# Scores of eight heads as two row tiles of 32 partitions, keys spread once per batch

**Profile.** How to read it: one execution, slowest core, us unless ns; L and a number is a source line. 1 busy time by engine, 2 the same in 40 slices (tenths; PEclk the granted TensorE clock), 3 DMA queues, 4 the chain that set the end, 5 groups by cost and what they waited for, 6 DMA issues and landing times.

```text
span 4216.7 us, 87546 instructions
## 1 busy us (share of the span) xinstructions
PE 4112.9 (98%) x32576; PEld 2922.2 (69%) x32576; DVE 2716.3 (64%) x5914; ACT 2733.6 (65%) x4850; POOL 1597.5 (38%) x1316
## 2 busy tenths in 40 slices
PE   7999999999999999999999999999999999999998
PEld 4666677776667777777766767777776666777775
DVE  7766555567776655556787765655677776555565
ACT  4677766556667776655666777665566677666555
POOL 4444322234553432124455433223344543321233
PEclk9999999999999999999999999999999999999999
DMA  1000011000000001110000000101000000011000
GB/s 60 1 3 23 13 43 39 33 29 1 17 9 3 23 13 42 41 41 19 10 9 9 3 23 23 43 31 41 19 10 10 9 3 23 24 41 41 31 14 9
DMA packets 52621, 92.60 MB, mean 22 GB/s; under 512 B 11817, under 2 KB 35313, under 8 KB 51953
## 3 DMA queue, kind: packets, MB, share of 16 engines
q1 hardware_dynamic: 52208, 87.01, 6.3%
HBM read 82.80 MB, written 4.19 MB: 21 GB/s over the span
## 4 chain that ended last, share of the span: by engine, by line
PE 87%; DVE 6%; ACT 3%; DMA 1%; POOL 1%; issue 1%; SPq 0%; POOLq 0%; ACTq 0%; DVEq 0%
PE ps L952 19%; PE ps L965 14%; PE ps L1034 11%; PE ps L1042 10%; PE ps L977 8%; PE ps L985 3%; PE ps L926 3%; PE ps L997 2%; PE ps L955 2%; PE ps L935 2%; PE ps L910 2%; PE ps L1002 1%; PE ps L1091 1%; PE ps L1061 1%; DVE mx L1342 1%
## 5 line engine op out<-in xcount | busy, mean ns | idle before, releaser
L1531 POOL TENSOR_TENSOR kx<-kT,k_sb 128x616 f32<-128x616 f32 (+1 forms) x704 | 1038.4, 1475 | 1191.9 <-PE ps L952 621.5
L952 PE MATMUL ps<-kx,qT 128*128 128x308 f32 (+1 forms) x2816 | 1067.7, 488 | 16.4 <-DVE pr L1348 7.1
L1342 DVE TENSOR_REDUCE mx<-ps 128x8 f32<-128x616 f32 (+1 forms) x704 | 671.7, 954 | 603.8 <-PE ps L952 341.5
L1190 ACT ACTIVATE pt<-ps 77x512 f32<-77x512 f32 (+1 forms) x1408 | 776.3, 591 | 268.1 <-PE ps L965 265.3
L1181 ACT ACTIVATE pr<-pr 128x616 f32<-128x616 f32 (+1 forms) x704 | 588.0, 837 | 359.5 <-DVE pr L1348 354.7
L965 PE MATMUL ps<-k_sb,pr 128*77 128x128 f32 (+1 forms) x5632 | 783.9, 277 | 2.4 <-ACT og L1199 1.5
L965 PEld LDWEIGHTS ps<-k_sb,pr 128*77 128x77 f32 (+1 forms) x5632 | 630.8, 145 | 168.7 <-issue 141.8
L1348 DVE TENSOR_TENSOR pr<-ps,mx 128x616 f32<-128x616 f32 (+1 forms) x704 | 671.5, 954 | 24.2
L952 PEld LDWEIGHTS ps<-kx,qT 128*128 128x128 f32 x2816 | 477.7, 190 | 253.0 <-issue 174.9
L1034 PE MATMUL ps<-hT,ew 128*128 128x512 f32 x1024 | 452.4, 594 | 3.7 <-DMA ew<-weights 3.6
L977 PE MATMUL ps<-pt,v 77*16 77x128 f32 (+2 forms) x11264 | 428.5, 275 | 2.7 <-ACT pt L1190 2.7
(11 more groups left out here) (168 smaller groups left out, 5076.9 us busy)
## 6 DMA issues: line engine op xcount, KB each, us to landing
ew<-weights SPq DMA_DIRECT2D x128, 512.0 KB, 4.7
x<-x SPq DMA_DIRECT2D x16, 256.0 KB, 3.2
out<-xh SPq DMA_DIRECT2D x16, 256.0 KB, 2.4
cT<-ctx_cols SPq DMA_DIRECT2D x16, 154.0 KB, 3.2
qT<-mask_pairs SPq DMA_DIRECT2D x16, 154.0 KB, 3.3
kx<-ctx_rows SPq DMA_DIRECT2D x16, 154.0 KB
w_sb<-weights SPq DMA_DIRECT2D x1, 1542.0 KB, 7.5
w_sb<-weights SPq DMA_DIRECT2D x1, 1280.0 KB
```

The costliest lines, as they stand in the source:

```text
L952: i = mm(o, qT[s][:, b * L:(b + 1) * L], k[:, 4 * j * keys:4 * (j + 1) * keys], start=True, stop=mask is None)
L1190: go_act(pt[s][0:keys, q % 2, :], p[0:keys, :], ACT.Copy).then_inc(probsT_ready.sem, 1)
L1342: link(v_.tensor_reduce(m, tile, AX.X, ALU.max, negate=True))
L1531: tell(pool, g_.tensor_tensor(dst, kT[s][:, b * keys:(b + 1) * keys].unsqueeze(1).broadcast_to([128, 8, keys]), masks.unsqueeze(2).broadca ...
```

**Old kernel.**

| | before |
|---|---|
| median of 3 runs | 4222.94 us (4222.19 to 4223.15) |
| profiled execution: its time, its span | 4218.46 us, 4216.7 us |
| TensorE matmul busy | 4112.9 us (98%), granted clock 0.998 of full |
| VectorE, ScalarE, GpSimd busy | 2716.3 (64%), 2733.6 (65%), 1597.5 us (38%) |
| chain that ended last, by engine | TensorE 87%, VectorE 6%, ScalarE 3% |
| score matmuls (L952) | 1067.7 us busy, 18.7% of the chain |
| GpSimd spreading keys (L1531) | 1038.4 us busy |
| longest wait of score matmuls for VectorE / for spread keys | 7.1 us / 0.8 us in the whole run |

**Reference program.**

```python
scores = jnp.einsum('bhqd,bhkd->bhqk', q, k) / jnp.sqrt(jnp.float32(dh))   # then a mask in three of the six
attn = jax.nn.softmax(scores, axis=-1)
out = jnp.einsum('bhqk,bhkd->bhqd', attn, v)
out = out.transpose(0, 2, 1, 3).reshape(q_in.shape[0], q_in.shape[1], D) @ out_w.T + out_b
```

**Change tried.** The score matmuls of a unit no longer contract over 128 partitions. Four heads lie in a block of 32 partitions (64 in the attention with 8 heads), and one matmul takes only that block of queries and keys; the second matmul takes the next block, into the neighbouring bank. Zeros are now needed only between the four heads of a block, so one spread per batch, with four copies, serves both units of a batch; it was one spread of eight copies per unit. A stream's buffer then holds four batches of spread keys. Both masks of a unit go ahead of both score matmuls. A small table of head positions is made once at the start. The durations in the model are replaced, any two neighbouring banks can be taken for scores, and priorities and phases were searched anew. The core of the diff (other replaced durations and waits that only follow the new names are left out):

```diff
         if n < len(units):
-            out += [("spread", a, s, *units[n]), ("scores", a, s, *units[n])]
+            if not units[n][1]:
+                out.append(("spread", a, s, units[n][0]))
+            out.append(("scores", a, s, *units[n]))
         if 3 <= n and units[n - 3][1] == t.halves - 1:
...
     if kind == "spread":
-        return [(G, 1.93 if t.own else 1.25)]
+        return [(G, 0.08 + 0.00178 * 4 * keys)]
     if kind == "scores":
-        mask = 0.0 if t.mask is None else 0.3 + 0.0034 * keys
-        return [(P, pe(4 * keys, 2) + mask), (V, 2.55 if t.own else 1.7), (A, act(8 * keys))]
+        mask = 0.0 if t.mask is None else 2 * (0.02 + 0.0004 * 4 * keys)
+        return [(P, 0.25 + 0.00195 * 4 * keys + mask), (V, 2.52 if t.own else 1.67), (A, act(8 * keys, 0.5))]
...
-        n = units.index(args[2:])
-        return ([(None, (t.project, a, s, "k"), None)]
+        return [(None, (t.project, a, s, "k"), None)]
...
-            option = min(banks_of(step), key=lambda o: max(bank_free[b] for b in o))
-            clear = max(bank_free[b] for b in option)
-            if clear == FOREVER:
+            free_now = [bank_free[b] + HOP <= t for b in range(8)] + [False]
+
+            def cost(o):
+                clear = max(bank_free[b] for b in o)
+                beside = sum(free_now[b - 1] + free_now[b + 1] for b in o)
+                return max(clear + HOP, t), beside, -sum(bank_free[b] for b in o)
+            option = min(banks_of(step), key=cost)
+            if max(bank_free[b] for b in option) == FOREVER:
                 return None
-            t = max(t, clear + HOP)
+            t = cost(option)[0]
...
-LEAD = 2.64378649
-PHASES = (0, 0.270197968, 0.113519094, 0.191236723)
-STAY = 60.9002828
-EAGER = {"load": -0.2, "values": 0.4, "bias": 3.4, "spread": -17.7, "scores": 0.1, "turn_out": 0.3,
-         "bias_mlp": -2.6, "hidden": 11.7, "mlp": 24.1, "context": 2.5, "fetch": -0.7, "route": 13,
-         "gates": 0.6, "up": 0.5, "down": -0.3, "step_size": 3.9, "step_size2": -1.1, "decay_in": -1.4,
-         "pairs": 12.7, "z": 1.7, "rows": 0.1, "gate_norm": 2.4, "mamba_out": 0.1, "store": 9}
-ANY = [(b,) for b in (7, 6, 5, 4, 3, 2, 1, 0)]
-BANKS = {"scores": [(0, 1), (2, 3), (4, 5), (6, 7)], "rope": [(4, 5), (6, 7), (0, 1), (2, 3)]}
...
+ONE = [(b,) for b in range(8)]
+TWO = [(b, b + 1) for b in range(7)]
+
+
 def banks_of(step):
-    return BANKS.get(step[0]) or (ANY if step[0] in WITH_PSUM else None)
+
+    return TWO if step[0] in ("rope", "scores") else ONE if step[0] in WITH_PSUM else None
...
+        in_tiles = sb("in_tiles", [128, 8])
+        in_tile = {16: in_tiles[:, 0:4], 8: in_tiles[:, 4:8]}
...
+        spread_keys = Ring([t.rearrange("p (b k) -> p b k", b=NB) for t in flat_kx])
...
                     a, s, b, h = args
                     t, keys = of_attention(a)
-                    pe.wait_ge(*keys_spread(a, s, b, h))
-                    first = b == 0 and h == 0
-                    if first:
+                    pe.wait_ge(*keys_spread(a, s, b))
+                    if b == 0:
                         pe.wait_ge(*(rope_ready if t.rope else proj_ready)(a, s, "q"))
                     mask = {"causal": causal16, "keys": mk16[:], "pairs": mp16[s][:, b, :], None: None}[t.mask]
-                    if first and t.mask == "pairs":
+                    if b == 0 and t.mask == "pairs":
                         pe.wait_ge(*mask_ready(s))
-                    k = kx[s][:, pl.slot(step, 2), :]
-                    for j in range(2):
-                        o = bank(pl, step, j)[:, 0:4 * keys]
-                        i = mm(o, qT[s][:, b * L:(b + 1) * L], k[:, 4 * j * keys:4 * (j + 1) * keys],
-                               start=True, stop=mask is None)
-                        if mask is not None:
-                            i = mm(o.rearrange("p (h k) -> p h k", h=4), ident16,
-                                   mask.unsqueeze(1).broadcast_to([128, 4, keys]), start=False, stop=True)
+                    tiles = t.heads // 4
+                    outs = [bank(pl, step, j)[:, 0:4 * keys] for j in range(2)]
+                    if mask is not None:
+                        for o in outs:
+                            mm(o.rearrange("p (h k) -> p h k", h=4), ident16,
+                               mask.unsqueeze(1).broadcast_to([128, 4, keys]), start=True, stop=False)
+                    high = 128 // tiles
+                    for j, o in enumerate(outs):
+                        r = slice(high * (2 * h + j), high * (2 * h + j + 1))
+                        i = mm(o, qT[s][r, b * L:(b + 1) * L], spread_keys[s][r, pl.slot(("spread", a, s, b), NB), 0:4 * keys],
+                               start=mask is None, stop=True)
                     i.then_inc(scores_made.sem, 1)
...
+            for heads in (16, 8):
+                link(nc.vector.tensor_reduce(in_tile[heads], K(f"heads{heads}").rearrange("p (g j) -> p j g", j=4), AX.X,
+                                             ALU.add))
...
-                    a, s, b, h = args
+                    a, s, b = args
                     t, keys = of_attention(a)
-                    if b == 0 and h == 0:
+                    if b == 0:
                         pool.wait_ge(*(rope_ready if t.rope else proj_ready)(a, s, "k"))
-                    old = pl.earlier(step, 2)
+                    old = pl.earlier(step, NB)
                     if old:
-                        pool.wait_ge(*scores_made(*old[1:]))
-                    dst = kx[s][:, pl.slot(step, 2), 0:8 * keys].rearrange("p (h k) -> p h k", h=8)
-                    masks = K("heads16")[:, 8 * h:8 * h + 8] if t.heads == 16 else K("heads8")
+                        pool.wait_ge(*scores_made(*old[1:], ATT[old[1]].halves - 1))
                     tell(pool, g_.tensor_tensor(
-                        dst, kT[s][:, b * keys:(b + 1) * keys].unsqueeze(1).broadcast_to([128, 8, keys]),
-                        masks.unsqueeze(2).broadcast_to([128, 8, keys]), ALU.mult), keys_spread, *args)
+                        spread_keys[s][:, pl.slot(step, NB), 0:4 * keys].rearrange("p (h k) -> p h k", h=4),
+                        kT[s][:, b * keys:(b + 1) * keys].unsqueeze(1).broadcast_to([128, 4, keys]),
+                        in_tile[t.heads].unsqueeze(2).broadcast_to([128, 4, keys]), ALU.mult), keys_spread, *args)
                 elif kind == "decay_in":
 
                     s, b = args
```

More of the change, by code:

```diff
@@ L200, in act @@
 def act(n, bias=0.0):
-    return 0.165 + 0.00086 * n + 0.1 * bias
+    return 0.06 + 0.00082 * n + 0.1 * bias
 def parts(step):
@@ L218, in parts @@
     if kind == "stats":
-        return [(V, 0.45 * NB + 0.5), (G, 1.25)]
+        return [(V, 1.9 if step[1] == NORM_RMS else 1.6), (G, 1.25)]
     if kind == "apply":
-        return [(A, 0.28 * NB)]
+        return [(A, 1.18 if step[1] == NORM_RMS else 1.55)]
     if kind == "norm":
-        return [(P, 0.11 * NB), (A, act(n, 1.0))]
+        return [(P, 0.11 * NB), (A, act(n, 1.2))]
     if kind == "final":
-        return [(A, 0.28 * NB)]
+        return [(A, 1.55)]
     if kind in ("bias", "bias_mlp"):
@@ L230, in parts @@
     if kind == "rope":
-        return [(P, pe(wide, 2)), (V, 0.3 + 0.005 * wide)]
+        return [(P, pe(wide, 2)), (V, 0.65 + 0.0033 * wide)]
     if kind == "values":
-        return [(P, pe(D, NB)), (V, 0.16 + 0.27 * NB / 2)]
+        return [(P, pe(D, NB) + 0.04), (V, 0.72)]
     if kind == "spread":
-        return [(G, 1.93 if t.own else 1.25)]
+        return [(G, 0.08 + 0.00178 * 4 * keys)]
     if kind == "scores":
-        mask = 0.0 if t.mask is None else 0.3 + 0.0034 * keys
-        return [(P, pe(4 * keys, 2) + mask), (V, 2.55 if t.own else 1.7), (A, act(8 * keys))]
+        mask = 0.0 if t.mask is None else 2 * (0.02 + 0.0004 * 4 * keys)
@@ L239, in parts @@
+        return [(P, 0.25 + 0.00195 * 4 * keys + mask), (V, 2.52 if t.own else 1.67), (A, act(8 * keys, 0.5))]
     if kind == "turn":
-        return [(P, 0.45), (A, 0.6)]
+        return [(P, 0.44), (A, 0.48)]
     if kind == "mix":
-        return [(P, 0.5), (A, 0.38)]
+        return [(P, 0.56), (A, 0.27)]
     if kind == "regroup":
-        return [(P, 0.11 * t.quads + 0.02), (V, 0.65)]
+        return [(P, 0.11 * t.quads + 0.06), (V, 0.62)]
     if kind == "turn_out":
-        return [(P, 0.11 * NB), (A, act(n, 1.0))]
+        return [(P, 0.11 * NB + 0.02), (A, act(n, 1.0))]
@@ L247, in parts @@
     if kind == "out":
-        return [(P, pe(D, NB)), (V, 0.16 + 0.135 * NB)]
+        return [(P, pe(D, NB)), (V, 0.72)]
     return {
[L250 to L260, removed]
@@ L261, in parts @@
-        "mamba_out": [(P, pe(D, 2 * NB)), (V, 0.16 + 0.135 * NB)], "store": [(G, 0.64 * NB), (Y, 0.1)],
+        "hidden": [(P, pe(n)), (A, act(n, 1.0))], "mlp": [(P, pe(D, 4 * NB)), (V, 0.72)],
+        "route": [(P, 0.81), (V, 0.68), (A, 0.14)],
+        "gates": [(V, 3.2), (P, 0.11 * NB), (A, act(n))],
```

(54 more changed lines are left out.)

**Predicted.** TensorE was taken to bound the kernel (98% busy, 87% of the chain); some 60% of a 362 us saving on score matmuls, about 220 us, with possible 10 us order effects either way, gave 4000 us, range 3880 to 4100.

**Effect.** The kernel now needs 4.2% less time.

The changed kernel takes 4046.16 us (median of 4 runs, 4040.51 to 4049.89), before 4222.74: a ratio of 0.9581 (0.9564 to 0.9597), 176.6 us less.

The account below looks back on a forecast made before the run.

Parts of the forecast that it names:

- How well two tiles overlap: Score matmuls on two row tiles: some 60% of the better sum (362 us) saved, about 220 us, as two fill less well than four.
- perfect overlap: Score matmuls fully side by side plus 0.13 us: 0.99 us of 1.72 and 0.65 of 1.04 per unit, saving 362 us.
- Work off TensorE comes off the end one for one: Whole kernel: score matmuls hardly wait for anybody, so work taken from TensorE shortens the run nearly one for one.
- masks keep their time: Mask matmuls on TensorE: claimed to take as long as before, so no change.
- The price of 0.13 us for changing tiles: TensorE, per unit: about 0.13 us for starting and changing tiles, taken from the value mixing's 0.56 us against 0.43.
- The lighter spread is worth almost nothing by itself: GpSimd's spread of keys: making it lighter was claimed to gain almost nothing by itself.

**Why the prediction held, and which of its terms were wrong.**

The forecast of 4000 us (3880 to 4100) and the direction held; 4046.16 us was measured. The main cause is what it named: TensorE bounds the kernel, and two score matmuls on different row tiles run at the same time. With both matmuls put on the same row tile the kernel took 4533.9 us, with all 128 partitions contracted again 4219.0 us, against 4046.2 us with the tiles apart. By itself, in the old order, the narrowing with the masks put first brought 4222.7 down to 4099.8 us, a lighter spread on top of that to 4069.6, and the once-per-batch spread, bank choice, new durations and new order together brought the rest.

Two terms were mis-sized, in opposite directions, and that they partly cancel is luck: with the saving on the score steps as measured (321 us) and taken off the end one for one, the same sum would have given about 3900 us.

- **How well two tiles overlap.** The forecast took 60% of a perfect overlap, about 220 us, since two tiles might fill less well than four. A 308 unit fell from 1.04 to 0.72 us and a 512 unit from 1.72 to 1.05, within 0.07 us of the perfect overlap that it had reckoned (0.65 and 0.99). Score steps with their masks gave 321 us, and 314 against the kernel that contracts all 128 partitions in the same order. No row stood behind the discount; the value mixing before, four column tiles at once, had come within 0.13 us of perfect overlap.
- **Work off TensorE comes off the end one for one.** It did not: of the 314 us that separate narrow from full contraction in the same order, 173 reached the end. Idle time grew from 89 to 128 us, and all other TensorE steps by 101 us although nothing in them was changed. These 101 us have three parts. Some 27 us fell into stretches at the 1.2 GHz level (granted clock 0.987 against 0.995). The step right behind a score step lost some 40 us: away from low-clock stretches its time beyond its columns at 2.4 GHz rose from 0.08 to 0.15 us on average over about 590 of them. It stayed at 0.13 us where that step was the mixing of values, which uses column tiles already. The remaining 34 us sit in steps that follow other steps, 22 of them in the transposes of probabilities. There the weight loads, which run ahead of the matmuls, waited longer for ScalarE, which copies the transposed probabilities out of the banks. With all 128 partitions contracted, then with row tiles (us, times, longest):

```profile
PEld ps L979 <- ACT pt L1204: 8.2, 31, 0.5
PEld ps L979 <- ACT pt L1204: 40.9, 83, 0.9
```

So with TensorE faster, the softmax on VectorE and ScalarE is less often ready ahead of it, and TensorE's share of the chain is 75%, against 84% with full contraction in the same order and 87% before. That these waits make up the 34 us is likely, not shown.

Smaller points: "masks keep their time" failed. The pair of masks in a 512 unit went from 0.43 to 0.53 us, and all masks cost 26 us more than before. It is the row tiles behind them that do it: with all 128 partitions contracted in the same order the masks took 108 us, with row tiles 141. The price of 0.13 us for changing tiles was too low for a unit as a whole: its score step runs about 0.18 us beyond its columns (0.03 with full contraction), and 0.07 more falls on the next step, about 0.25 us. The Trainium skill says (TensorEngine Tiling (Array Packing), Key Properties) that a change of tiling mode drains TensorE, and that different tiles work in parallel. This trace agrees with both: those 0.25 us, and 0.72 us for two matmuls of 308 columns on two tiles against 1.22 on one.

"The lighter spread is worth almost nothing by itself" held only as long as the contraction was full: there the spread, order and banks together brought 4 us, no more than the runs of one kernel differ. With row tiles, the halved spread gained 30 us in the old order, and a spread of four times the length in the new order cost 341 us, though score matmuls and masks had waited only 0.8 us for spread keys before and 1.5 us with row tiles alone. So that wait was the wrong thing to price it by. Part of the way can be seen: VectorE instructions that overlap GpSimd's take longer, and VectorE was 27 us less busy with the halved spread; how the rest comes about stays open. The search of priorities mattered as well: with the old weights the changed kernel took 4129.5 us.

**What to carry to other kernels.**

Narrow contractions are worth splitting into row tiles when at least two independent ones can be issued next to each other: it is the running side by side that pays, not the smaller contraction. Price a saving on the bound engine per unit with the changes of tiling it adds, to itself and to its neighbours, and then expect only part of it at the end (here 173 of 314 us), as the next engines come onto the chain. With an order fixed at build time, an engine's busy share says little about a step that stands ahead of the bound engine: a spread four times as long cost 341 us with GpSimd only 42% busy. Whether an order laid out anew for the longer spread would win this back was not tried.

**What the runs showed of the hardware.**

TensorE's granted clock fell although TensorE was not idle. With both narrow matmuls on one row tile TensorE was busy throughout the middle of the run and waited little, and the clock stood below full. Stretches of that kernel (busy us of each engine with instructions, then the granted clock, DMA share, GB/s):

```profile
1000.00:1500.00 500.00, 497.35 (x3542) 331.65 (x3542) 300.69 (x675) 318.75 (x534) 105.50 (x113) 0.96 0.07 22
1500.00:2000.00 500.00, 494.11 (x3776) 327.32 (x3775) 308.63 (x655) 333.41 (x590) 98.85 (x117) 0.96 0.06 20
```

TensorE was 99% busy there, and 0.96 is the mean of stretches at 2.4 GHz and others at 1.2 GHz. Over the whole run 4.6% of 4532 us, about 208 us, was lost to it, and 246 us where the fourfold spread made TensorE wait (clock 0.944). Waiting does not explain the first: with the same order and all 128 partitions contracted, TensorE idled more (89 against 77 us) and the clock stood at 0.995. So in this kernel the lower clock goes with narrow matmuls one after another; each of the two kernels was run once. The changed kernel lost most near its end, some 30 of 54 us in its last 200 us:

```profile
3920.00:3940.00 20.00, 17.82 (x116) 14.12 (x114) 12.04 (x31) 5.26 (x10) 3.55 (x3) 0.67 0.01 1
...
4000.00:4020.00 20.00, 19.37 (x159) 11.80 (x158) 8.63 (x13) 9.07 (x20) 0.00 (x0) 0.71 0.00 1
```

What two narrow matmuls side by side do to the clock (0.987), apart from the waits that come with them, was not isolated further.

VectorE instructions that overlap GpSimd's can take several times as long: with row tiles alone and eight copies per spread, one kind (128x256, in place) took 1.41 us on average where it overlapped GpSimd and 0.35 where it did not.
